# A pause in the scatter of token rows, and four moves of work around it

### What is the reference?

```python
def attention(query, ctx, group_prob, mask):
    q, k, v = heads(query @ wq + bq), heads(ctx @ wk + bk), heads(ctx @ wv + bv)
    attn = softmax(q @ k.T / sqrt(dh) + (1 - mask) * -1e9) * group_prob
    return merge(attn @ v) @ wo + bo

def ffn(h):
    normed = h * rsqrt(mean(h * h) + 1e-8) * norm_weight
    shared = relu(normed @ sw1 + sb1) @ sw2 + sb2          # 256 -> 1024 -> 256
    scores, idx = top_k(sigmoid(normed @ router_w.T), 2)   # 8 experts, two per token
    w = scores / (sum(scores) + 1e-6)
    routed = sum over the two: w * (relu(normed @ ew1[e] + eb1[e]) @ ew2[e] + eb2[e])
    return shared + routed

x = x + tanh(g_xattn[0]) * attention(layernorm(x), ctx, fside, mask)
x = x + tanh(g_ffn[0]) * ffn(layernorm(x))
```

### What was edited?

In ScalarE's attention steps the copy of the turned context (its second half) comes one head earlier. GpSimd spreads the inverse sums of the last sequence behind three of the products with the norm weight, not ahead of them. VectorE splits tile 0 of the shared expert before it chooses experts, and tile 1 before it places the pairs; its shared tile is cut into two functions for this. TensorE takes the results of tile 0 and the hidden products of tile 1 before it ranks the pairs. GpSimd's scatter stops after 14 of its 28 transfers until VectorE has made 18 splits, that is, the second of four of shared tile 4.

```diff
--- before.py
+++ after.py
@@ -648,7 +648,6 @@
                 step(t, t % 2, t // 2 + 1, (t + 1) // 2 + 1)
             step(B - 2, 0, B // 2, B // 2, more=False)
             step(B - 1, 1, B // 2, None, more=False, last=True)
-            spread_inverse(B - 1)
 
 
             def split_down(n, p):
@@ -662,6 +661,8 @@
 
             pool.wait_ge(in_small, 16 * SMALLS)
             for i in range(NT):
+                if i == 3:
+                    spread_inverse(B - 1)
                 if i == 2 * (H - PJ_FROM) - 2:
                     split_out(B - 1)
                 pool.wait_ge(n2_centered, i + 1)
@@ -674,6 +675,8 @@
             pool.wait_ge(slot_made, 1)
             pool.wait_ge(z_done, 16 * ZEROS)
             for i in range(NT):
+                if i == NT // 2:
+                    pool.wait_ge(h_split, NF // 2 * 4 + 2)
                 for j in range(2):
                     pool.indirect_dma_start(x_sent[:, :], bass.IndirectOffsetOnAxis(ap=slots[:, j, i:i + 1], axis=0),
                                             xpair[:, i], None).then_inc(scattered, 16)
@@ -807,7 +810,7 @@
                         copy_probs(t, n - LEAD + 1)
                     if n == LEAD - 2:
                         prep_piece(t + 1, GP, 1 - p)
-                    if t_next and not first and n == LEAD - 3:
+                    if t_next and not first and n == LEAD - 4:
                         prep_piece(t + 1, CTX1, 1 - p)
                     if t_next and n in PIECES:
                         prep_piece(t + 1, PIECES[n], 1 - p)
@@ -1219,10 +1222,12 @@
                 pe.matmul(rk, ones16[:, :], count16[:, 1].rearrange("p i e -> p (i e)"), start=False, stop=True).then_inc(rank_mm, 1)
                 pe.matmul(ps[:, PR[1], NT * E:(NT + 1) * E], ones16[:, :], count16[:, 2, 0], start=True, stop=True).then_inc(rank_mm, 1)
 
-            rank_pairs()
             pe.wait_ge(w2_lo, 1)
             results(0, 0)
-            with pe.Fori(1, ST - 1) as i:
+            hidden(0, shared_rows(1))
+            rank_pairs()
+            results(1, 0)
+            with pe.Fori(2, ST - 1) as i:
                 shared_tile(i)
             shared_tile(ST - 1)
             pe.wait_ge(tiles_made, 1)
@@ -1461,8 +1466,6 @@
                 normal_low(2 * j + 1)
 
 
-            dve.wait_ge(rl_mm, NT)
-            dve.wait_ge(sum_zero, E + 3)
             logit = ps[:, PR[1], P:P + NT * E].rearrange("p (i e) -> p i e", e=E)
 
             def spread(col):
@@ -1482,16 +1485,20 @@
                     src, to = buf(k % 2), buf((k + 1) % 2)
                     then(dve.tensor_tensor(to[:, pad:pad + n], src[:, pad:pad + n], src[:, pad - 2 ** k:pad - 2 ** k + n], ALU.add))
 
-            choose(logit, 0)
-            then(dve.scalar_tensor_tensor(rt[:, 2], rt[:, 0], -BIG, logit, ALU.mult, ALU.add))
-            choose(rt[:, 2], 1)
-            then(dve.tensor_tensor(before[:, 0, NTP:NTP + NT], rt[:, 0], rt[:, 1], ALU.add))
-            then(dve.tensor_copy(count16[:, 0], before[:, 0, NTP:NTP + NT]))
-
-            running(lambda k: before[:, k], NT, NTP, 4)
-            then(dve.tensor_copy(count16[:, 1], before[:, 0, NTP - 1:NTP - 1 + NT]))
-            dve.tensor_copy(count16[:, 2, 0], before[:, 0, NTP + NT - 1]).then_inc(cnt_made, 1)
-            dve.tensor_copy(xwords[:, :, 1], top[:, 2]).then_inc(word_made, 1)
+            def choose_experts():
+
+                dve.wait_ge(rl_mm, NT)
+                dve.wait_ge(sum_zero, E + 3)
+                choose(logit, 0)
+                then(dve.scalar_tensor_tensor(rt[:, 2], rt[:, 0], -BIG, logit, ALU.mult, ALU.add))
+                choose(rt[:, 2], 1)
+                then(dve.tensor_tensor(before[:, 0, NTP:NTP + NT], rt[:, 0], rt[:, 1], ALU.add))
+                then(dve.tensor_copy(count16[:, 0], before[:, 0, NTP:NTP + NT]))
+
+                running(lambda k: before[:, k], NT, NTP, 4)
+                then(dve.tensor_copy(count16[:, 1], before[:, 0, NTP - 1:NTP - 1 + NT]))
+                dve.tensor_copy(count16[:, 2, 0], before[:, 0, NTP + NT - 1]).then_inc(cnt_made, 1)
+                dve.tensor_copy(xwords[:, :, 1], top[:, 2]).then_inc(word_made, 1)
 
             def place_pairs():
 
@@ -1524,9 +1531,8 @@
                 dve.wait_ge(w1_hi, n + 1)
                 dve.tensor_tensor(w1[:, p, LO], w1s[:, :, :], w1[:, p, HI], ALU.subtract).then_inc(w1_lo, 1)
 
-            def shared_tile(i):
-
-                split_hidden(i)
+            def add_shared(i):
+
                 two = bass.ds(2 * i, 2)
                 dve.tensor_tensor(x_sb[:, two], x_sb[:, two], sb2_bc[:, :].unsqueeze(1).to_broadcast([P, 2, D]), ALU.add).then_inc(sb2_added, 1)
                 dve.wait_ge(sb2_added, i + 1)
@@ -1548,14 +1554,19 @@
                 then(dve.tensor_tensor(top[:, 6:8], top[:, 6:8], top[:, 9].unsqueeze(1).to_broadcast([P, 2, NT]), ALU.mult))
 
             then(dve.tensor_scalar(sb2_bc[:, :], sb2_bc[:, :], gates[:, 1:2], None, ALU.mult))
-            shared_tile(0)
+            split_hidden(0)
+            choose_experts()
+            add_shared(0)
+            split_hidden(1)
             place_pairs()
-            shared_tile(1)
+            add_shared(1)
             split_up_low(1, 1)
-            shared_tile(2)
+            split_hidden(2)
+            add_shared(2)
             weigh_pairs()
             with dve.Fori(3, ST) as i:
-                shared_tile(i)
+                split_hidden(i)
+                add_shared(i)
 
             dve.wait_ge(z_done, 16 * ZEROS)
             dve.wait_ge(in_b2, 16)
```

### What did one profiled run look like?

One profiled execution on the slowest core, in us unless ns is written; L12 is line 12 of the kernel. 1 busy time (PEld: TensorE's weight loads), 2 busy tenths in 40 slices (PEclk: granted clock), 3 DMA queues, 4 the chain that ended last, 5 costly groups with the idle time before them and its releaser, 6 DMA issues.

```text
span 661.1 us, 18993 instructions
## 1 busy us (share of the span) xinstructions
PE 583.0 (88%) x6006; PEld 490.9 (74%) x6006; DVE 435.1 (66%) x1182; ACT 429.8 (65%) x1071; POOL 311.7 (47%) x357
## 2 busy tenths in 40 slices
PE   2679999999999999999958894799999999999950
PEld 2347888888888888888747781588888888888840
DVE  5957888888888888888985651245555536536327
ACT  4367888888888888888847531347565656656330
POOL 8303655544444447763360177143476555558120
PEclk9898999999999999999986896799999999999995
DMA  8724657776565566734110042021544643552228
GB/s 230 177 72 104 171 138 192 207 201 151 144 150 150 149 151 154 166 93 138 63 64 2 12 149 104 24 79 38 155 151 120 193 119 104 129 159 56 57 71 311
DMA packets 106777, 84.29 MB, mean 127 GB/s; under 512 B 42915, under 2 KB 100517, under 8 KB 106606
## 3 DMA queue, kind: packets, MB, share of 16 engines
q1 hardware_dynamic: 103694, 75.59, 43.5%
q0 software_dynamic: 3040, 8.16, 3.4%
HBM read 50.45 MB, written 28.30 MB: 119 GB/s over the span
## 4 chain that ended last, share of the span: by engine, by line
PE 61%; issue 8%; ACT 6%; DVE 6%; POOL 5%; DMA 4%; SPq 1%; POOLq 0%; ACTq 0%; DVEq 0%
PE ps L1204 15%; PE ps L1177 14%; PE ps L1028 10%; PE ps L1046 5%; PE ps L945 5%; PE ps L1015 5%; PE ps L976 4%; ACT probs L804 3%; POOL w L661 2%; ACT ctxT L728 2%; DMA probs<-x_sent 2%; POOL w L659 2%; DVE probs L1351 1%; DVE x_sb L1588 1%; PE ps L1170 1%
## 5 line engine op out<-in xcount | busy, mean ns | idle before, releaser
L1028 PE MATMUL ps<-ident,probs 112*125 112x112 f32 x768 | 193.1, 277 | 1.1 <-ACT arena L795 0.5
L804 ACT ACTIVATE probs<-probs,negmax 112x375 f32<-112x375 f32 x256 | 154.4, 606 | 12.6 <-DVE negmax L1351 12.1
L863 ACT ACTIVATE arena<-ps,b 128x256 f32<-128x256 f32 x192 | 79.5, 464 | 123.2 <-PE ps L1177 108.9
L1028 PEld LDWEIGHTS ps<-ident,probs 112*125 112x125 f32 x768 | 139.5, 188 | 22.4 <-issue 9.2
L1204 PE MATMUL ps<-w,arena 128*128 128x256 f16 x1152 | 136.6, 278 | 12.1 <-issue 10.7
L1351 DVE CUSTOM_DVE_ANT_0 probs<-ps,neg 112x375 f32<-112x375 f32 x256 | 136.8, 540 | 5.0 <-issue 1.3
L1520 DVE TENSOR_TENSOR arena<-arena 128x512 f16<-128x512 f32 x96 | 74.6, 785 | 96.1 <-ACT arena L868 86.8
L1204 PEld LDWEIGHTS ps<-w,arena 128*128 128x128 f16 x1152 | 113.7, 99 | 31.5 <-issue 16.2
L1363 DVE TENSOR_TENSOR arena<-ps,gpT 125x336 f32<-125x336 f32 x192 | 97.1, 506 | 39.8 <-PE ps L1028 35.9
L561 POOL TENSOR_TENSOR probs<-probs,gp_in 112x375 f32<-112x375 f32 x64 | 58.7, 917 | 133.2 <-ACT probs L804 132.6
L1177 PE MATMUL ps<-probs,w 128*128 x816 | 92.1, 273 | 1.0 <-issue 0.4
(11 more groups left out here) (176 smaller groups left out, 800.8 us busy)
## 6 DMA issues: line engine op xcount, KB each, us to landing
kst<-k_scratch SPq DMA_DIRECT2D x64, 140.6 KB, 3.7
w1s<-in_L_ffn_ew_dram SPq DMA_DIRECT2D x8, 1024.0 KB
w2s<-in_L_ffn_ew_dram SPq DMA_DIRECT2D x8, 1024.0 KB, 5.7
x_sent<-y_sb SPq DMA_DIRECT2D x12, 516.0 KB, 6.0
ctx_in<-in_ctx_dram SPq DMA_DIRECT2D x16, 375.0 KB
k_scratch<-kT SPq DMA_DIRECT2D x32, 187.5 KB, 2.5
arena<-y_back SPq DMA_DIRECT2D x7, 512.0 KB, 6.9
k_scratch<-kT SPq DMA_DIRECT2D x32, 93.8 KB, 2.0
```

The source lines that it names most:

```text
L804: act.activation(probs[:, n % PROBS], probs[:, n % PROBS], ACT.Exp, bias=negmax[:, p, n:n + 1], scale=-1.0, accum_out=rowsum[:, p, ORDER[n ...
L863: act.activation(hid32[:, f], ps[:, f // 2 % 4, f % 2 * TILE:(f % 2 + 1) * TILE], ACT.Relu, bias=b1[:, f, e:e + 1]).then_inc(h_relu, 1)
L1028: mm = pe.transpose(ps[0:KP, PT[n % 2], c * S:(c + 1) * S], probs[:, n % PROBS, c * KP:(c + 1) * KP], ident[0:S, 0:S])
```

### What were the times without the change?

| | us |
|---|---|
| median of the timed runs | 659.84 |
| the profiled execution's own time | 662.9 |
| its span | 661.1 |
| TensorE busy (matmuls) | 583.0 (88%) |
| VectorE busy | 435.1 (66%) |
| ScalarE busy | 429.8 (65%) |
| GpSimd busy | 311.7 (47%) |
| the chain that ended last: TensorE | 61% |
| the chain that ended last: issue | 8% |

### What happened to the run time?

Faster: a run takes 1.6% less time than it did.

The kernel takes 650.42 us after the change (median of 4 runs, 649.03 to 651.71), against 660.78 us before (4 runs: the three of the median given above and one more, 658.57 to 664.95): a ratio of 0.9839, with a 95% interval of 0.9803 to 0.9875. It is 10.4 us faster.

What follows compares the result with a forecast made beforehand. After attention, TensorE was taken to bound the kernel as long as its instructions reach it, which fails during the scatter. From 660 us, 17 for the scattered rows and 4 for attention gave 639, put at 640, range 632 to 654.

Steps and rivals of the forecast that it cites:

- What bounds the kernel during the scatter: After attention: TensorE bounds while instructions reach it; during GpSimd's scatter supply fails, TensorE busy 7.33 of 20 us.
- The step that failed: Scatter: pausing makes two streams of 14, shorter than the 17 or so harmless transfers, recovering about 17 of 20 us.
- The reorder at the shared expert's start: Shared expert's start: splitting tile 0 earlier and ranking later removes TensorE's 1.84 us wait and the restart, about 3 us.
- The second limit: First expert tile: scattered rows land near 439 us, against a start at 456.18 before, so the gain is 17 us.
- The copy in attention: Attention: the earlier context copy removes most of TensorE's 4.5 us in 14 waits, about 4 us.
- The moved spread of the last sums: Moving GpSimd's spread of the last sums changes little, 0 to 2 us.
- The way to slower: Each burst starves whatever its length, and the copy delays exponentials by 0.5 us per step: about 672 us; slower: 0.07.

### Why was the prediction right in its direction and too large in its size?

The forecast was 640 us, in a range of 632 to 654, faster; measured were 650.42 us. Half of the forecast gain of 20 us came, and most of it from another place than forecast: about 17 us were to come from the scatter of token rows and about 4 from attention.

**The main cause** of the 10.4 us is the context copy that ScalarE makes one head earlier in attention. With that one line changed the kernel took 654.19 us against 661.32 us, ratio 0.9886, which is 1.14 of the 1.61 points of the whole change (0.9839). The rest needs the pause: with the copy and the pause alone the kernel took 650.72 us, ratio 0.9810, as fast as the whole change within the intervals.

**What bounds the kernel during the scatter: right, as to what one sees.** The prediction said that TensorE, ScalarE and VectorE starve beside GpSimd's long stream of transfers. Before, TensorE moved only 28 products in 20 us there. With the 28 transfers cut into five bursts, of 6, 6, 6, 6 and 4, the starving all but goes: TensorE is busy 53.24 of 55.49 us. That instructions are what is lacking, as the prediction read it, is not shown.

**The step that failed: that two bursts of 14 give back most of the 20 us, about 17.** The prediction argued that some 17 transfers had done no harm, so 14 would do none. Both bursts starved the engines: from 384.80 to 393.46 us and from 414.66 to 427.60, together 21.6 us against the 20.19 us of before (398.26 to 418.45), though TensorE moved 51 products in them and not 27. The shared expert with all its waits became only 3.5 us shorter. The error was to read a count of harmless transfers out of one trace. The count was high: 15 transfers, not 17, had begun by 398.26, so 14 were hardly fewer. And in that trace the 1 MB load of expert weights at 386.99 interrupted the scatter, and the starving began 11.3 us behind it. After the change that load comes at 374.41, only 2.8 us into the scatter, and the starving begins 10.4 us behind it; in the second burst, with no such load, it begins 9.6 us after the start (405.05 to 414.66). In every kernel that was run, where a long starved stretch set in, 7 or 8 transfers had begun since the start of the stream, or since that load where it fell into the stream; of the 15 of before, 8 came behind the load. A burst of 14 lasts about 18 us, too long; one of 6 lasts 7.3 to 8.9 us and did almost no harm, with gaps of at most 0.8 us at its end. That the load resets the count is read from these onsets; the load is issued while a transfer runs that is itself stretched (2.83 us before, 2.18 us after), and no run separates the two.

**The reorder at the shared expert's start: right as far as it went, and incomplete.** TensorE takes tile 0's results and tile 1's hidden products before it ranks the pairs; this was to save about 3 us of waiting for the counts. From its first hidden product to its first result the trace shows 2.18 us less. But it also moves the scatter against the load of expert weights, and that was not counted: with all moves but the pause the kernel took 658.96 us, ratio 0.9954 (0.9934 to 0.9974), slower than with the copy alone (0.9857 to 0.9914), with a starved stretch of 27.7 us. The pause first of all keeps the reorder from doing harm; with the pause in, the reorder and the moved spread of sums gain nothing that these runs can measure.

**The second limit: right in kind, and its date in part by luck.** The prediction let the scattered rows land near 439 us however early TensorE is free: 18 us of transfers from 407 us on, then 8.5 us to the first transposed load and 5.9 us to the second. Measured were 18.3 us from 405.05, then 9.1 and 5.9 us, so the second load was issued at 438.34. The lengths held. The date fits by luck: it left out what attention gains (forecast at about 4 us, 7.75 us in the trace), and the starving of the first burst, which was not forecast, took time back. In the kernel after this limit did not bind, as TensorE came to the first expert tile only at 442.00 and waited for no rows. It did bind with the scatter in five bursts: TensorE was free at 424.95 and began the first expert tile at 439.20, after 14.09 us of waiting, and the time was 648.81 us, no measurable gain on two bursts. There the fifth burst was let go only at 418.48, by the last shared tile, so this does not show how early the rows can land. The split that frees the second of two bursts ended near 396.6 us in that kernel; with the measured 18.3, 9.1 and 5.9 us behind it the second load would be issued near 430 us. That is an estimate, and no run tests it: what a pause that starves nothing would give stays open.

**The copy in attention: right in mechanism, undersized.** Forecast were about 4 us, from TensorE's 14 waits of 4.5 us in the matmul's row. The weight load's row of the same product waited 7.0 us, and the copy alone gained 7.1 us in the timed runs.

**The moved spread of the last sums: 0 to 2 us forecast.** GpSimd's idle time of 5.41 us there is gone, and from the last four-head product to the last product of attention the trace shows 0.76 us less, but the move was not run by itself.

**The way to slower did not come about.** It had every burst starve the engines and the earlier copy delay the exponentials. Both bursts did starve them, but for 8.6 and 12.9 us, against 27.7 us in one stream with all moves but the pause; and the copy alone made the kernel faster.

The Trainium skill, in "Runtime: NRT & Kernel Launch", section "Instruction fetch mechanics", says that a taken branch to a page outside the fetch window forces a fetch before execution goes on, and gives this as one reason why kernels prefer full unrolling where possible. Here the runs do not bear out unrolling as a remedy: with the loops written out and no pause the kernel took 657.43 us, against 658.96 us with loops and no pause, which is inside the intervals, and starved for 29.7 us. What exactly the engines lack in these stretches stays open. The prediction called it instruction supply; the rows say only "issue", that is, a wait for nothing the profile shows.

### What carries over to other kernels?

Before pausing a stream of GpSimd's indirect transfers, measure from the trace how long a stream runs before other engines starve, counted from its start or from the last interruption, and cut bursts shorter than that; here 7 or 8 transfers, or 9 to 12 us, so bursts of 6 and not 14. Price TensorE's waits by the weight load's row as well as by the matmul's: here the first showed 7.0 us, the second 4.5 us, and the gain was 7.1 us. When a stage is to be shortened, write down when its successor's data lands, and what lets it start: with five bursts TensorE was free early and then waited 14 us for rows, the last of which had been let go late.

### What did the runs show of the hardware that was not expected?

A steady scatter of row transfers at about 95 GB/s slows three other engines at once to single instructions, with only 0.27 of the DMA engines' time in use (383.4 to 411.1 us without the pause). No packet of the instruction queues moves in that stretch. Straight code starves as looped code does (29.7 us).

TensorE's granted clock falls in these stretches to the lower level, 1.2 GHz (0.50 from 394 to 410 us without the pause), and comes back late: the 48 products behind the first stretch after the change took 6.36 us, against 5.24 us in the next row of the chain.

One transfer of the scatter took 2.18 us in place of 0.97. The timeline of the kernel after:

```profile
372.10 2.28 DVE L1532 TENSOR_TENSOR w<-w1s,w 128x2048 f16<-128x2048 f32 x1
...
373.05 2.18 POOL L681 DMA_INDIRECT x_sent<-qT,slots  x1 [0.30 <-issue]
...
375.54 0.98 POOL L681 DMA_INDIRECT x_sent<-qT,slots  x1 [0.31 <-issue]
```

It ran beside VectorE's split of w1, which took 2.28 us. The Trainium skill, in "SBUF — State Buffer", section "SBUF: two separate sides", says that GpSimd cannot write the descriptors of its transfers while VectorE runs an operation that locks it out of the ports they share, and this row fits that. It is not what starves the engines, as VectorE is nearly idle in the starved stretches (2.49 of 27.7 us without the pause).
